# One unrolled first stage for a graph kernel: set-up, layer norm and histogram merged, with equal sources counted by TensorE

### Which function is being tuned?

```python
h = jnp.maximum(_layernorm(x, axis=-1), 0.0)          # (50000, 128), this stage: h_tab[0]
x = x + _L0_gnn_ref(h, edge_index, ...)               # two convolutions, then batch norm
    # sort_conv: msgs = x[src]; blank_p = W @ blank + b
    # a node without edges gets the blank row: o_tab is filled with it, then rows with edges are scattered over it
h = jnp.maximum(_layernorm(x, axis=-1), 0.0)
x = x + _L1_gnn_ref(h, edge_index, ...)               # five steps of
    # messages = h[col] @ W_msg.T + b_msg; agg = segment_sum(messages, row); GRU cell
```

### Which lines change?

The first two blocks become one, with every chunk written out instead of looped. Sources are loaded first, then one chunk of x, then the parameters and destinations. Four buffers of x (a fifth for the last chunk) and four sets of one-hots replace two. The broadcast of all sources and the comparison with it are gone: a column's transposed one-hot is multiplied with itself on TensorE (`psE`), which marks the edge pairs with equal low digit; VectorE masks the pairs that are in order (`same`), and a second matmul adds their high digits into the look-up in `psL`, so that one reduction gives `occ`. Transposes, their copies and the low one-hots are made four columns at a time. The blank product sits between the columns of chunk 0, the index lists after chunk 3. Normalised rows are written two chunks behind the statistics. The blank rows of the second table are written during the first convolution.

```diff
-                def load(i, par, use):
-                    sp.wait_ge(s_xfree[par], use + 1)
...
-                    for q in range(2):
-                        sp.dma_start(of[q][bass.ds(i, 1)].rearrange("c p n -> (c p) n"), filled[q][:]
-                                     ).then_inc(s_fill, 16)
+                def load(i):
+                    if i >= XR:
+                        sp.wait_ge(s_rows, RT * (i - XR + 1))
+                    sp.dma_start(xb[x_buf(i)][:], xf[i]).then_inc(s_xin[x_buf(i)], 16)
...
+                sp.wait_ge(s_bo, 1)
+                for i in range(NCH):
+                    if XR <= i < NCH - 1:
+                        load(i)
+                    sp.dma_start(of[i], filled[0][:]).then_inc(s_fill, 16)
+                sp.wait_ge(s_fill, 16 * NCH)
...
+                pool.wait_ge(s_dig, 1)
+                for i in range(NCH):
+                    if i >= HR:
+                        pool.wait_ge(s_red, EQ * (i - HR + 1))
+                    for q in range(EQ):
+                        j = EQ * i + q
+                        nc.gpsimd.tensor_scalar(hot_hi[:, i % HR, q, :], iota_w[:], hif[:, j:j + 1], None,
+                                                ALU.is_equal).then_inc(s_hot, 1)
...
+                def ones_of_low(i):
+                    if i >= HR:
+                        dve.wait_ge(s_cnt, EQ * (i - HR + 1))
+                    nc.vector.tensor_tensor(hot_lo[:, i % HR], iota_w[:, 0:P].unsqueeze(1).to_broadcast([P, EQ, P]),
+                                            lof[:, EQ * i:EQ * (i + 1)].unsqueeze(2).to_broadcast([P, EQ, P]),
+                                            ALU.is_equal).then_inc(s_low, 1)
+                def mask(i):
+                    dve.wait_ge(s_same, i + 1)
+                    if i >= 2:
+                        dve.wait_ge(s_look, EQ * (i - 1))
+                    nc.vector.tensor_tensor(same[:, i % 2], psE[:], later[:].unsqueeze(1).to_broadcast([P, EQ, P]),
+                                            ALU.mult).then_inc(s_mask, 1)
...
+                for i in range(NCH):
+                    for q in range(EQ):
...
+                        reduce(EQ * i + q)
+                        if q == 0 and i + 3 < NCH:
+                            ones_of_low(i + 3)
+                        if q == 1 and i:
+                            columns(i - 1)
+                        if q == 2 and i + 1 < NCH:
+                            mask(i + 1)
+                        row_stats(i, 2 * q, 2 * q + 2)
+                    moments(i)
+                    if i == 3:
+                        edge_indices()
...
+                def turned(i):
...
+                        ins = nc.tensor.transpose(psT[i % 2][:, q, :], hot_lo[:, i % HR, q, :], identb[:])
+                def pairs(i):
...
+                        ins = nc.tensor.matmul(psE[:, q, :], hotT[:, i % 2, q, :], hotT[:, i % 2, q, :],
+                                               start=True, stop=True)
...
+                        pe.wait_ge(s_hot, j + 1)
+                        if j:
+                            pe.wait_ge(s_run, j)
+                        nc.tensor.matmul(psC[:], hot_lo[:, i % HR, q, :], hot_hi[:, i % HR, q, :], start=j == 0, stop=True,
+                                         skip_group_check=True).then_inc(s_cnt, 1)
+                        if j >= EQ:
+                            pe.wait_ge(s_red, j - EQ + 1)
+                        nc.tensor.matmul(psL[q][:], hotT[:, i % 2, q, :], cnt_lo[:, j % EQ, :], start=True, stop=False)
+                        if q == 0:
+                            pe.wait_ge(s_mask, i + 1)
+                        nc.tensor.matmul(psL[q][:], same[:, i % 2, q, :], hot_hi[:, i % HR, q, :], start=False, stop=True
+                                         ).then_inc(s_look, 1)
...
+                def kept(i):
...
+                    nc.scalar.activation(hotT[:, i % 2], psT[i % 2][:], ACT.Copy).then_inc(s_hotc, 1)
+                def count(j):
...
+                    nc.scalar.activation(cnt_lo[:, (j + 1) % EQ, :], psC[:], ACT.Copy).then_inc(s_run, 1)
...
+                for i in range(NCH + 2):
+                    if i + 1 < NCH:
+                        kept(i + 1)
+                    if 1 <= i <= NCH:
+                        roots(i - 1)
+                    for q in range(EQ):
+                        if i < NCH:
+                            count(EQ * i + q)
+                        if i >= 2:
+                            rows(i - 2, 2 * q, 2 * q + 2)
...
+                if layer == 0:
+                    s_fill = stage_sem(n + "blank_rows")
+                    @block.sync
+                    def _(sp):
...
+                        for i in range(NC):
+                            sp.wait_ge(s_used, i + 1)
+                            upto = NCH * (i + 1) // NC
+                            for k in range(done, upto):
+                                sp.dma_start(of[k], filled[1][:]).then_inc(s_fill, 16)
+                            done = upto
```

More of the change, by code:

```diff
@@ L35 @@
 SO0 = 126
+XR = 4
+HR = 4
 SR = 4
@@ L62, in wait @@
         self.eng.wait_ge(self.sem, self.here())
[L65 to L118, removed]
 def table_rows(nc, st, pos, inner, tile):
@@ L202, in build @@
         node_pos = sb("node_pos", [P, HI], I32)
-        s_ld = sem("s1_load")
         s_ms = sem("s1_memset")
         s_io = sem("s1_iota")
+        s_src = sem("s1_sources")
+        s_par = sem("s1_parameters")
+        s_dst = sem("s1_destinations")
         s_dv = sem("s1_dve")
-        s_pe = sem("s1_pe")
+        s_dig = sem("s1_digits")
+        s_xin = [sem(f"s1_x{i}") for i in range(XR + 1)]
+        s_st = sem("s1_stats")
+        s_mv = sem("s1_mv")
+        s_root = sem("s1_root")
+        s_rec = sem("s1_rec")
+        s_cols = sem("s1_cols")
+        s_rows = sem("s1_rows")
+        s_hout = [sem("s1_h0"), sem("s1_h1")]
+        s_low = sem("s1_low")
+        s_hot = sem("s1_hot")
+        s_hotT = sem("s1_hotT")
+        s_hotc = sem("s1_hotc")
+        s_same = sem("s1_same")
+        s_mask = sem("s1_mask")
+        s_cnt = sem("s1_cnt")
+        s_run = sem("s1_run")
+        s_look = sem("s1_look")
+        s_red = sem("s1_red")
+        s_blw = sem("s1_blank_w")
+        s_pbl = sem("s1_blank_product")
+        s_bp = sem("s1_blank_row")
+        s_bo = sem("s1_blank_o")
+        s_fill = sem("s1_fill")
         blank_o = [sb("blank_o0", [P, D]), sb("blank_o1", [P, D])]
@@ L228, in build @@
             tmpg = sb("tmpg", [P, EC], F32, c1)
-            pbl = [pb(f"pbl{i}", [P, D], F32, c1) for i in range(2)]
+            xb = [sb(f"xb{i}", [P, RT, D], F32, c1) for i in range(XR + 1)]
+            hb = [sb(f"hb{i}", [P, RT, D], F32, c1) for i in range(2)]
+            stats = sb("stats", [P, RT, 6], F32, c1)
+            mv = sb("mv", [P, 2, RT, 2], F32, c1)
+            root = sb("root", [P, 2, RT], F32, c1)
+            cols = sb("ln_cols", [P, 2, 2, RT], F32, c1)
+            lof = sb("lof", [P, EC], F32, c1)
@@ new lines, in build @@
+            hif = sb("hif", [P, EC], F32, c1)
+            lo_i = sb("lo_i", [P, EC], I32, c1)
+            hi_i = sb("hi_i", [P, EC], I32, c1)
+            hot_lo = sb("hot_lo", [P, HR, EQ, P], BF16, c1)
+            hot_hi = sb("hot_hi", [P, HR, EQ, HI], BF16, c1)
+            hotT = sb("hotT", [P, 2, EQ, P], F32, c1)
+            same = sb("same", [P, 2, EQ, P], BF16, c1)
+            junk = sb("junk", [P, 2, HI], F32, c1)
+            psT = [pb(f"psT{i}", [P, EQ, P], BF16, c1) for i in range(2)]
@@ L230, in build, with x_buf @@
+            psE = pb("psE", [P, EQ, P], F32, c1)
+            psC = pb("psC", [P, HI], F32, c1)
+            psL = [pb(f"psL{i}", [P, HI], F32, c1) for i in range(EQ)]
             block = c1.enter_context(nc.Block())
-            loads = []
+            def x_buf(i):
+                return XR if i == NCH - 1 else i % XR
             @block.sync
             def _(sp):
-                sp.wait_ge(s_ms, 2)
                 m = (P - 1) * EC
[L237 to L247, removed]
@@ new lines, in _, with edges @@
+                last = (NCH - 1) * P * RT
+                xf = x[0:last, :].rearrange("(c p t) f -> c p t f", p=P, t=RT)
+                of = o_tab[0].rearrange("(c p t) f -> c p (t f)", p=P, t=RT)
+                def edges(t, s, o, done):
+                    for ins in (sp.dma_start(t[0:P - 1, o:o + EC], s[0:m].rearrange("(p j) -> p j", j=EC)),
+                                sp.dma_start(t[P - 1:P, o:o + EREM], s[m:E].rearrange("(p j) -> p j", p=1)),
+                                sp.dma_start(t[0:P - 2, o + EC:o + EC + 3],
+                                             s[EC:m].rearrange("(p j) -> p j", j=EC)[:, 0:3]),
+                                sp.dma_start(t[P - 2:P - 1, o + EC:o + EC + 3],
+                                             s[m:m + 3].rearrange("(p j) -> p j", p=1))):
+                        ins.then_inc(done, 16)
@@ L252, in _ @@
[L252 to L257, removed]
```

(197 more changed lines are left out.)

232 lines of the change are left out of this document (26 added, 206 removed).

### What did one profiled run look like?

The page is one execution under the profiler, slowest core; times in us unless marked ns, Lnnn a source line. Parts: engine busy times, 40 slices in busy tenths (PEclk is TensorE's granted clock), DMA queues, the critical chain, the costliest instruction groups (busy, mean ns, idle before and its releaser), DMA issues. The chain is left out here.

```text
span 6069.1 us, 59767 instructions
## 1 busy us (share of the span) xinstructions
PE 3915.4 (65%) x13552; PEld 2135.7 (35%) x13552; DVE 4012.0 (66%) x8207; ACT 2470.6 (41%) x4771; POOL 3402.0 (56%) x3449
## 2 busy tenths in 40 slices
PE   3554545740244491000888999989999998995498
PEld 1222222310022140000665555555555544453343
DVE  5776666358766537885777766776687668663266
ACT  3664222221222131110666744664475457543333
POOL 2554777777577654776665700650073027567767
PEclk8786766875566695555999999999999999996599
DMA  5663111677411197773786633653465346663244
GB/s 219 216 226 120 45 46 46 232 253 250 143 46 46 42 311 217 205 208 103 249 259 200 200 128 130 191 175 131 141 202 159 130 157 204 193 217 109 53 131 123
DMA packets 574540, 979.61 MB, mean 161 GB/s; under 512 B 98392, under 2 KB 250862, under 8 KB 573980
## 3 DMA queue, kind: packets, MB, share of 16 engines
q1 hardware_dynamic: 459580, 761.44, 38.6%
q0 software_dynamic: 100544, 163.41, 10.0%
q10 hardware_dynamic: 14112, 51.39, 2.1%
HBM read 543.13 MB, written 438.34 MB: 162 GB/s over the span
## 5 line engine op out<-in xcount | busy, mean ns | idle before, releaser
L1630 POOL DMA_INDIRECT r_G<-msg_tab,srow x980 | 926.7, 946 | 1273.5 <-DMA msg_tab<-r_m 958.8
L855 PE MATMUL cv_psO<-cv_V,cv_cwi 128*128 128x448 f32 x896 | 473.0, 695 | 866.8 <-DVEq L841 866.8
L855 PEld LDWEIGHTS cv_psO<-cv_V,cv_cwi 128*128 128x128 f32 x896 | 217.7, 250 | 1122.1 <-issue 595.7
L1175 POOL DMA_INDIRECT x_tab<-a_r,node_pos x392 | 380.5, 971 | 232.1 <-issue 115.3
L1704 PE MATMUL r_psS<-r_sel,r_G 128*128 128x129 f32 x1960 | 326.9, 317 | 275.0 <-DMA r_G<-msg_tab,srow 157.4
L1809 DVE TENSOR_TENSOR agg<-r_psS,agg 128x129 f32 x980 | 283.3, 289 | 321.8 <-PE r_psS L1704 244.4
L721 POOL DMA_INDIRECT o_tab<-cv_ob,put_idx x392 | 388.5, 991 | 143.5 <-issue 111.6
L1673 PE MATMUL r_psHN<-r_hin,whh 128*128 128x512 f32 x882 | 458.1, 601 | 8.8 <-DMA r_hin<-ht_tab 8.7
L1678 PE MATMUL r_psR<-r_hin,whh 128*128 128x512 f32 x882 | 453.9, 596 | 0.0
L713 POOL DMA_INDIRECT cv_M<-h_tab,gat_src x392 | 374.3, 955 | 119.5 <-issue 119.5
L1662 PEld LDWEIGHTS r_psM<-wmsg,r_hnew 128*128 128x128 f32 x2744 | 349.0, 192 | 218.1 <-DVE r_hnew L1862 123.9
(11 more groups left out here) (263 smaller groups left out, 10036.2 us busy)
## 6 DMA issues: line engine op xcount, KB each, us to landing
r_hin<-ht_tab SPq DMA_DIRECT2D x441, 256.0 KB
msg_tab<-r_m SPq DMA_DIRECT2D x392, 256.0 KB
ht_tab<-r_hnew SPq DMA_DIRECT2D x343, 256.0 KB
o_tab<-o_blank SPq DMA_DIRECT2D x98, 512.0 KB, 6.4
st_h<-h_tab SPq DMA_DIRECT2D x98, 512.0 KB
st_o<-o_tab SPq DMA_DIRECT2D x98, 512.0 KB
i_x<-x_tab SPq DMA_DIRECT2D x49, 528.0 KB
r_x<-x_tab SPq DMA_DIRECT2D x98, 264.0 KB, 3.0
```

The source lines that it names most:

```text
L855: ins = nc.tensor.matmul(psO[:, h, 0:HW], cwi[m][:], V[i % 2][m][:, HW * h:HW * (h + 1)], start=m == 0, stop=m == 3)
L1175: pool.indirect_dma_start(x2_tab, bass.IndirectOffsetOnAxis(ap=node_pos[:, j:j + 1], axis=0), rb[i % RR][:, t, :], None).then_inc(s_out[i ...
L1630: pool.indirect_dma_start(G[g % GR][:, q, :], None, msg_tab[s % 3], bass.IndirectOffsetOnAxis(ap=srow[:, j:j + 1], axis=0)).then_inc(s_g[g ...
```

### What were the times without the change?

| what | before |
|---|---|
| median of three runs | 6062.97 us |
| the profiled execution, its time / span | 6070.89 us / 6069.1 us |
| mean granted TensorE clock over the span | 0.826 |
| the first block and the start of the second | 0 to 62 us |
| the loop over chunks | 62 to 556 us |
| the third block, up to the first gather | 556 to 579 us |
| first convolution | from 579 us |
| DMA in the loop | 104.33 MB, mean 211 GB/s |

### Faster or slower?

The kernel now needs 2.9% less time.

The changed kernel takes 5896.32 us (median of four runs, 5888.16 to 5900.05), against 6062.57 us before: ratio 0.9713, with a 95% interval of 0.9701 to 0.9724, or 166 us less.

| from the traces, us | before | after | difference |
|---|---|---|---|
| first low one-hot starts | 67.5 | 9.5 | -58 |
| from there to the last reduction (the loop) | 488.9 | 360.3 | -129 |
| from there to the first gather, which starts at 574.7 and 399.7 | 18.3 | 29.9 | +12 |
| main gathers to the last scatter of the first convolution (578.7 to 1089.9, 403.8 to 914.5) | 511.2 | 510.7 | 0 |

The account below looks back on a forecast made before the run. The round between engines was taken to bound the loop, with GpSimd's one-hots waiting for reductions. Minus 146, minus 40, plus 6, 12 and 5 us gave net minus 163 us: 5900 us, 8 in 10 between 5852 and 5960.

Parts of the forecast that it names:

- The step that failed: Loop over chunks: GpSimd's one-hots, 1.28 us each, wait 246 us for the previous reductions; four-deep one-hots let it run ahead.
- 7.1 us a chunk, from three engines almost equally loaded: Changed loop: ScalarE 6.5, VectorE near 6.2, TensorE about 6 us a chunk, in order; 348 us instead of 494.
- The loop term: Loop over 49 chunks: minus 146 us, with plus 6 us for the edge indices now inside it.
- The start: Before the loop: minus 40 us, as it starts near 22 us instead of 62.
- Trailing rows: End of the loop: plus 12 us because normalised rows trail two chunks.
- The first convolution: It takes 25.7 MB of blank rows: plus 5 us, little because GpSimd's issuing sets the pace there.
- The other side: TensorE's added work at half clock, chunk stays 10 us, moved writes delay gathers: 6080 us; no separate chance given.

### Why the prediction came close, and which step of it failed

The forecast was 5900 us, and 5896.32 us was measured. The total was right, in part by luck: the reason given for the shorter loop was not, and some terms erred in opposite directions.

**The main cause.** Each chunk of the old loop was one exchange in series: statistics, comparisons and moments on VectorE, then a root on ScalarE, then four columns between ScalarE and TensorE, then VectorE again. It took 9.59 us a chunk in mid-loop, about half of it on VectorE and half on ScalarE and TensorE. TensorE idled about 4 us in each chunk and its granted clock averaged 0.80. The change took VectorE's comparisons out of that exchange; made its low one-hots three chunks ahead, so that it no longer waits for the last count (75.7 us in the old loop, 0.1 us idle ahead of them now); and gave TensorE enough to do for a clock of 0.98. A chunk now takes 6.92 us. From the first low one-hot to the last reduction the loop fell from 488.9 to 360.3 us, and it starts 58 us earlier. The old loop's last chunk also waited 14.5 us for its rows of x; the changed kernel, which has a fifth buffer for them, has no such wait.

- **The comparisons are the largest piece that was isolated.** With them put back on VectorE in the changed kernel, their results unused, it took 5960.81 us, 64 us more of the 166 us gained, and a chunk 8.42 us. Moved behind the loop in the old kernel, they shortened the loop by only 31 us, as ScalarE, with rows to write and their store to issue, then took the root 0.75 us behind VectorE's moments instead of 0.09.
- **The clock is a second piece.** The old kernel with three useless products per chunk in TensorE's gap took 6034.78 us, 28 us less, at a granted clock of 0.90 instead of 0.79 between 100 and 350 us. The Trainium skill, "TensorE: Matmul & The Clock Gate", section "What's actually happening", says that the array's clock is gated by how busy TensorE has recently been; the traces agree in part: two look-up products of one column take 1.51 us or 0.82 us in the same kernel, and the added products raised the clock, but the old kernel with its comparisons behind the loop made more products in those 250 us, 448 instead of 421, at a clock of 0.76. The clock and the comparison overlap: putting the comparisons back also lowered the clock, from 1.00 to 0.90.
- **The step that failed: "GpSimd makes its four wide one-hots, 1.28 us each, only after the previous chunk's four reductions, and sits 246 us waiting for them", offered as what bounds the loop.** That a round between engines bounds it held; the link named did not. That wait was real and cost nothing that shows. With one-hots two chunks deep instead of four, the changed kernel took 5891.24 us, the same; four deep in the old one, with its loop written out as well, gave 22 us. An engine's longest wait is not the path: in the old timeline GpSimd ended a set of one-hots at 317.85 us (312.74 + 5.11), before the root at 318.70 us that let TensorE's columns start.
- **7.1 us a chunk, from three engines almost equally loaded**: the step in mid-loop was 6.92 us, so the number held, but the engines were not full. From 100 to 350 us VectorE was busy 206 us of 250, ScalarE 203, GpSimd 199, TensorE 190; that is 5.7, 5.6, 5.5 and 5.3 us a chunk, where 6.2, 6.5, 5.0 and about 6 were forecast. What set the step was again the link through the root: ScalarE copied the wide one-hots and took the root before it copied the count that TensorE stood waiting for. Copying that count first gave 5836.01 us and 5.87 us a chunk; between 100 and 310 us VectorE is then busy 199 of 210 us, and GpSimd's four one-hots take 5.5 us a chunk, so only there do the engines' own loads come near the step.
- **The loop term** was minus 146 us plus 6 us for the edge indices; minus 129 us was measured, from a first low one-hot at 67.5 us where the forecast counted from 62. **The start** was put at minus 40 us and came to minus 58 us: sources arrive first and x no longer queues behind a broadcast. These two errors nearly cancel, which is luck. That the wait for the broadcast alone was not worth its 31.8 us shows in the old kernel with its comparisons behind the loop: VectorE no longer waited for the broadcast there, but 31.6 us for x.
- **Trailing rows**, plus 12 us, came out as plus 12 us, from the last reduction to the first gather; VectorE stands idle for 9.4 us there while ScalarE writes the last two chunks' rows.
- **The first convolution**, plus 5 us for 25.7 MB of blank rows, cost nothing: 510.7 us from gathers to the last scatter, 511.2 us before, although the DMA share rose from 0.16 to 0.30. GpSimd, which issues the gathers and scatters, waited for other engines for 12.7 us in that stretch, so its issuing sets the pace, as forecast.
- **The other side**, a TensorE at half clock, did not come: with more work on it in a shorter loop, its clock rose from 0.80 to 0.98.

What stays open is the rest of the loop's 129 us. The comparison (64 us) and the clock (28 us) are not additive, and the gain from writing the loop out, from handling four columns in one instruction, from writing the rows two chunks later and from making the low one-hots ahead was not measured piece by piece. Four sets of low one-hots in the old loop, which would take VectorE's wait for the last count away alone, is the run that is missing.

### What carries over to other kernels?

Look for the link that closes the exchange between engines: not the longest wait, but the instruction that several engines reach one after the other, and then for what stands ahead of it in an in-order program without needing to. A wait on several semaphores names one engine; before buffers are deepened for it, change that engine's lead and see whether the wait moves. Where TensorE idles inside such an exchange, its lower clock can lengthen the same exchange: here its look-up products fell from 674 to 504 ns with more work on it, so work moved to it can cost less than its rows at the old clock say.

### What did the runs show that I had not expected?

Moving the root behind the columns in the old kernel, to spare ScalarE 124 us of waiting for statistics, made it 94 us slower (6156.69 us): VectorE then waited 62.8 us in 250 us for that root, and the granted clock fell to 0.70. As long as both engines need the root within a chunk, neither of the two places tried is free. In the changed kernel VectorE uses it one chunk later and does not wait for it; the exchange through ScalarE's root remains.

Useless products made a kernel 28 us faster, and taking comparisons out of the old loop lowered TensorE's clock from 0.79 to 0.76 between 100 and 350 us. Behind the exchange that was shortened there stood another one, nearly as long: ScalarE's own round of root, columns, rows and store, 8.94 us a chunk where the first took 9.59.

GpSimd's one-hots became slower with the same shape, 1393 ns in the mean instead of 1277, the longest 2347 ns, while VectorE's low one-hots became single instructions that read two operands from SBUF. The Trainium skill, "GPSIMD Engine Reference", section "1. Specifications", says that GpSimd shares its SBUF interfaces with VectorE and contends with VectorE instructions that have two SBUF inputs; the trace fits that. The 46 one-hots that start while VectorE's low one-hots are running took 1.80 us in the mean, and 149 of the other 150 took 1.25 to 1.35 us; in the kernel before, with low one-hots of one such input, those that start so took 1.29 us. No run was made to isolate it, and it cost nothing that shows, as GpSimd was not on the path.
